# A message-passing layer with gathered neighbour rows: the 25 rows of a tile taken as three parts of nine buffer rows with a running maximum

## What was changed

The two buffers of 25 rows become a ring of three parts of nine rows. GpSimd fills part 0 with nine gathered rows, part 1 with eight and part 2 with eight, and waits before each part until VectorE has reduced what the part held for the tile before. VectorE reduces part 0 into the first row of part 1, part 1 (nine rows with that one) into the first row of part 2, and part 2 into `agg`. For tile n+1 the first reduction stands behind the second layer norm's statistics of tile n, the second one at the end of tile n, behind `unpack_segments` and the mixer's steps; the third one stands where the reduction of all 25 rows stood.

```diff
--- before.py
+++ after.py
@@ -39,6 +39,10 @@
 CAND = S + 1
 TOP = 32
 ROWS = N + 1
+PARTS = (9, 8, 8)
+NPART = len(PARTS)
+PART_ROWS = 9
+FIRST_ROW = [sum(PARTS[:c]) for c in range(NPART)]
 LN_EPS = 1e-5
 BIG = 3.0e38
 TOTAL = B * TILES
@@ -120,6 +124,8 @@
         floor = sb("floor", [P, 2])
         gathered = sb("gathered", [P, 2, S * C])
         agg = sb("agg", [P, C])
+        ring = gathered[:, :, :].rearrange("p s c -> p (s c)")[:, 0:NPART * PART_ROWS * C].rearrange(
+            "p (q c) -> p q c", q=NPART)
         agg_f = sb("agg_f", [P, C])
         x_t = sb("x_t", [P, 2, C])
         xn_t = sb("xn_t", [P, 2, C])
@@ -209,7 +215,7 @@
         lnx_landed = [sem(f"lnx_landed{s}") for s in range(2)]
         table_stored = [sem(f"table_stored{s}") for s in range(2)]
         zero_rows_stored = sem("zero_rows_stored")
-        rows_gathered = [sem(f"rows_gathered{s}") for s in range(2)]
+        rows_gathered = [sem(f"rows_gathered{c}") for c in range(NPART)]
         out_stored = [sem(f"out_stored{s}") for s in range(2)]
         weights_landed = sem("weights_landed")
         slices_landed = sem("slices_landed")
@@ -226,7 +232,7 @@
         neg_a_ready = sem("neg_a_ready")
         adj_used = sem("adj_used")
         indices_ready = sem("indices_ready")
-        gather_free = sem("gather_free")
+        part_free = sem("part_free")
         gathers_begun = sem("gathers_begun")
         agg_ready = sem("agg_ready")
         ln1_var_ready = sem("ln1_var_ready")
@@ -481,7 +487,7 @@
                         sp.dma_start(adj_t[:, :], adj_rows[bass.ds((n + 6) * P, P), :]).then_inc(adj_landed, 16)
 
             over_batches_by_table(sp, pair)
-            sp.wait_ge(gather_free, TOTAL + 2)
+            sp.wait_ge(part_free, NPART * TOTAL + NPART)
             sp.dma_start(out_bias, out_b[0, :].partition_broadcast(P)).then_inc(out_bias_landed, 16)
             for m in range(LEFT, LEFT + 2):
                 load_to_finish(m, m % 2, m // 2 + 1)
@@ -575,14 +581,16 @@
 
                     pool.wait_ge(table_stored[0], 16 * (PAIRS * (b + 1) + 1))
                     pool.wait_ge(table_stored[1], 16 * (PAIRS * (b + 1) + 1))
-                    pool.wait_ge(gather_free, n + 1)
                     pool.wait_ge(indices_ready, n + 1)
-                    pool.sem_inc(gathers_begun, 1)
-                    for k in range(S):
-                        pool.indirect_dma_start(
-                            out=gathered[:, s, k * C:(k + 1) * C], out_offset=None, in_=tables[own],
-                            in_offset=bass.IndirectOffsetOnAxis(ap=indices[:, s, k:k + 1], axis=0),
-                        ).then_inc(rows_gathered[s], 16)
+                    for c in range(NPART):
+                        pool.wait_ge(part_free, NPART * n + c + 1)
+                        pool.sem_inc(gathers_begun, 1)
+                        for j in range(PARTS[c]):
+                            row, k = PART_ROWS - PARTS[c] + j, FIRST_ROW[c] + j
+                            pool.indirect_dma_start(
+                                out=ring[:, c, row * C:(row + 1) * C], out_offset=None, in_=tables[own],
+                                in_offset=bass.IndirectOffsetOnAxis(ap=indices[:, s, k:k + 1], axis=0),
+                            ).then_inc(rows_gathered[c], 16)
 
             over_batches_by_table(pool, pair)
 
@@ -653,7 +661,7 @@
             v.drain()
             v.sem_inc(dve_consts, 1)
 
-            v.sem_inc(gather_free, 2)
+            v.sem_inc(part_free, NPART)
             v.sem_inc(x_free, 1)
             v.sem_inc(swt_kept, 2)
             v.sem_inc(out_ready, 2)
@@ -749,16 +757,28 @@
                 v.wait_ge(swt_kept, m + 3)
                 v.tensor_tensor(norm_sum[:, :], norm_sum[:, :], norm_part[:, s, :], ALU.add).then_inc(norm_used, 1)
 
+            def running_maximum(m, c):
+
+                if c > 0:
+                    v.drain()
+                v.wait_ge(rows_gathered[c], 16 * PARTS[c] * (m + 1))
+                v.tensor_reduce(ring[:, c + 1, 0:C], ring[:, c, :].rearrange("p (k c) -> p c k", k=PART_ROWS), AX_X,
+                                ALU.max).then_inc(part_free, 1)
+
+            running_maximum(0, 0)
+            running_maximum(0, 1)
+            v.drain()
+
             def pair(b, i, prepare, finish, mixing):
                 p = b * PAIRS + i
                 for s in range(2):
                     n = 2 * p + s
 
-                    v.wait_ge(rows_gathered[s], 16 * S * (p + 1))
+                    v.wait_ge(rows_gathered[2], 16 * PARTS[2] * (n + 1))
                     if exists(n + 2):
                         table_indices(s)
-                    v.tensor_reduce(agg[:, :], gathered[:, s, :].rearrange("p (k c) -> p c k", k=S), AX_X, ALU.max
-                                    ).then_inc(gather_free, 1)
+                    v.tensor_reduce(agg[:, :], ring[:, 2, :].rearrange("p (k c) -> p c k", k=PART_ROWS), AX_X, ALU.max
+                                    ).then_inc(part_free, 1)
                     v.drain()
                     v.tensor_scalar(agg_f[:, :], agg[:, :], floor[:, s:s + 1], None, ALU.max).then_inc(agg_ready, 1)
                     ending = to_finish(n, p, s) if finish else []
@@ -796,10 +816,15 @@
                     v.bn_stats(stats2[:, :], x2[:, s, :]).then_inc(x_free, 1)
                     v.drain()
                     v.bn_aggr(mv2[:, :], stats2[:, :]).then_inc(ln2_var_ready, 1)
+                    if exists(n + 1):
+                        running_maximum(n + 1, 0)
                     if exists(n + 4):
                         unpack_segments()
                     if mixing:
                         mix_steps(b, i, s, 2)
+                    if exists(n + 1):
+                        running_maximum(n + 1, 1)
+                        v.drain()
 
             def copy_sums(done):
                 v.drain()
```

## What the kernel has to compute

```python
    # _L0_gnn_ref: S = 25, X is the layer-normed x
    vals, idx = jax.lax.top_k(scores, S)          # scores: -column index where adj != 0, else -inf
    valid = vals > neg_inf
    feats = jax.vmap(lambda x, i: x[i])(X, idx)
    feats = jnp.where(valid[..., None], feats, neg_inf)
    agg = feats.max(axis=2)
    agg = jnp.where((degree <= S)[..., None], jnp.maximum(agg, 0.0), agg)
    out = jax.nn.relu(jnp.einsum('bnf,fo->bno', jnp.concatenate([X, agg], axis=-1), W) + b)

    x = x + _L0_gnn_ref(adj, _layernorm(x, axis=-1), L0_gnn_W, L0_gnn_b)
    x = x + _L0_ffn_ref(_layernorm(x, axis=-1), ...)
```

## Baseline

| what | value |
|---|---|
| time, median of 3 | 4223.28 us (4219.12 to 4224.62) |
| the profiled execution | 4225.85 us, span in the trace 4224.0 us |
| GpSimd busy | 3067.0 us, 73% of the span |
| VectorE busy | 3102.8 us, 73% |
| TensorE matmul busy | 2497.1 us, 59% |
| ScalarE busy | 1708.9 us, 40% |
| L582, the indirect DMAs | 3200 of them, 3055.2 us busy, 955 ns each, 1002.3 us idle before them |
| L760, the maximum over 25 rows | 128 of them, 1402.1 us, 10954 ns each |
| granted TensorE clock, mean | 0.726 of full speed |

### Profiler output for the unedited kernel

How to read it: one execution, slowest core, us unless ns; L and a number is a source line. 1 busy time by engine, 2 the same in 40 slices (tenths; PEclk the granted TensorE clock), 3 DMA queues, 4 the chain that set the end, 5 groups by cost and what they waited for, 6 DMA issues and landing times.

```text
span 4224.0 us, 39680 instructions
## 1 busy us (share of the span) xinstructions
PE 2497.1 (59%) x7792; PEld 1390.7 (33%) x7792; DVE 3102.8 (73%) x5765; ACT 1708.9 (40%) x4940; POOL 3067.0 (73%) x3252
## 2 busy tenths in 40 slices
PE   2444445655567556665566555666556665667568
PEld 1222222332334323342333322333333432334336
DVE  6766768867778767787777877778768877678643
ACT  3443434443344443453444443444434444334220
POOL 6777777777777777777777777777777777777740
PEclk9666667677676777676677777767767776667767
DMA  7555555555555565565555565556555565555533
GB/s 240 170 167 172 164 172 163 162 181 188 174 176 187 188 196 177 174 192 186 176 187 179 181 201 173 177 173 197 186 188 177 174 200 176 177 162 184 166 110 102
DMA packets 342740, 747.27 MB, mean 177 GB/s; under 512 B 73195, under 2 KB 189551, under 8 KB 326128
## 3 DMA queue, kind: packets, MB, share of 16 engines
q0 software_dynamic: 153600, 419.64, 33.2%
q1 hardware_dynamic: 170480, 291.64, 20.2%
q10 hardware_dynamic: 18432, 33.56, 2.1%
HBM read 660.67 MB, written 83.89 MB: 176 GB/s over the span
## 4 chain that ended last, share of the span: by engine, by line
POOL 37%; issue 15%; PE 13%; DVE 13%; ACT 8%; DVEq 8%; DMA 4%; ACTq 1%; POOLq 0%; SPq 0%
POOL sb_gathered L582 37%; DVE sb_agg L760 7%; DVEq L762 6%; DMA sb_gathered<-normed_table,sb_indices 4%; ACT sb_expo L986 2%; ACT sb_mask L977 2%; PE bank L1138 1%; PE bank L1210 1%; PE bank L1149 1%; ACT sb_mask L980 1%; PE bank L1283 1%; PE bank L1267 1%; PE bank L1230 1%; DMA sb_sw_cur<-turned_weights 1%; ACTq L979 1%
## 5 line engine op out<-in xcount | busy, mean ns | idle before, releaser
L582 POOL DMA_INDIRECT sb_gathered<-normed_table,sb_indices x3200 | 3055.2, 955 | 1002.3 <-issue 984.0
L760 DVE TENSOR_REDUCE sb_agg<-sb_gathered 128x256 f32<-128x6400 f32 x128 | 1402.1, 10954 | 7.3 <-DMA sb_gathered<-normed_table,sb_indices 7.3
L1210 PE MATMUL bank<-sb_gnn_w,sb_h_t 128*128 128x256 f32 x1024 | 466.3, 634 | 723.9 <-ACT sb_h_t L1026 723.9
L986 ACT ACTIVATE sb_expo<-bank,sb_head_neg 128x64 f32<-128x64 f32 x1024 | 305.4, 323 | 1447.6 <-DVE sb_head_neg L737 1447.6
L1210 PEld LDWEIGHTS bank<-sb_gnn_w,sb_h_t 128*128 128x128 f32 x1024 | 314.9, 322 | 833.3 <-ACT sb_h_t L1026 766.6
L977 ACT ACTIVATE sb_mask<-sb_adj_t 128x2048 bf16<-128x2048 int32 x128 | 504.7, 3943 | 35.8 <-DMA sb_adj_t<-in_adj 35.8
L1205 PE MATMUL bank<-sb_ident,sb_agg_f 128*128 128x128 f32 x256 | 74.0, 384 | 493.2 <-DVE sb_agg_f L763 493.2
L997 ACT ACTIVATE sb_swt_out<-bank 128x128 f32<-128x128 f32 x512 | 134.9, 278 | 528.4 <-PE bank L1156 528.4
L1159 PE MATMUL bank<-sb_sw,sb_xn 128*128 128x512 f32 x512 | 345.6, 813 | 0.0
L1149 PE MATMUL bank<-sb_mask,sb_pack 128*128 128x256 bf16 x1024 | 191.6, 350 | 220.2 <-ACT sb_mask L980 195.9
L1230 PE MATMUL bank<-sb_wlog,sb_xn_t 128*128 128x512 f32 x512 | 270.2, 653 | 60.6 <-ACT sb_xn_t L1037 60.6
(11 more groups left out here) (198 smaller groups left out, 3631.1 us busy)
## 6 DMA issues: line engine op xcount, KB each, us to landing
sb_adj_t<-in_adj SPq DMA_DIRECT2D x128, 1024.0 KB
sb_gathered<-normed_table,sb_indices POOLq DMA_INDIRECT x3200
turned_weights<-sb_swt_out ACTq DMA_DIRECT2D x128, 256.0 KB, 6.2
sb_sw_cur<-turned_weights SPq DMA_DIRECT2D x112, 256.0 KB, 6.7
sb_x_t<-in_x SPq DMA_DIRECT2D x128, 128.0 KB
sb_xn_t<-normed_table SPq DMA_DIRECT2D x128, 128.0 KB, 6.3
x_rows<-sb_x SPq DMA_DIRECT2D x128, 128.0 KB
sb_ln_x<-in_x SPq DMA_DIRECT2D x112, 128.0 KB
```

The source lines that it names most:

```text
L582: pool.indirect_dma_start(out=gathered[:, s, k * C:(k + 1) * C], out_offset=None, in_=tables[own], in_offset=bass.IndirectOffsetOnAxis(ap= ...
L760: v.tensor_reduce(agg[:, :], gathered[:, s, :].rearrange("p (k c) -> p c k", k=S), AX_X, ALU.max).then_inc(gather_free, 1)
L986: last = nc.scalar.activation(expo[:, cols], bank[5][:, cols], ACT.Exp, bias=head_neg[:, h:h + 1], accum_out=head_sum[:, h:h + 1])
L1210: mm(bank[4][:, 0:C], h_t[:, k, :], wg[:, k, :], start=(k == 0), stop=False)
```

## On the chip

Change in run time: +0.95%.

The changed kernel takes 4262.35 us (median of 4 runs, 4255.75 to 4267.11), the kernel before 4221.2 us beside it (4217.69 to 4224.62). The ratio is 1.0095, with a 95% interval of 1.0082 to 1.0107: 41 us longer. A second measurement of both kernels gave 1.0088 (1.0070 to 1.0107). The profiled execution of the changed kernel has a span of 4265.3 us, against 4224.0 us before.

A forecast was written before the change was run, and what follows sets the result against it. The prediction took GpSimd's indirect DMAs to bound the kernel. Added waits of 64 us, less 18 us of old waits and 7 us of tail, made it 39 us longer: 4262 us, between 4222 and 4300, slower with chance 0.73.

The forecast's parts named there:

- GpSimd bounds the kernel: GpSimd's 3200 indirect DMAs follow each other every 1.25 us, 4000 us in all; time lost by GpSimd does not come back.
- The tail becomes 7 us shorter: Behind the last gather, reducing nine rows should take 4 us instead of 10.94 us.
- 18 us of waits in the kernel before would go: GpSimd's waits for a buffer, 18.3 us in the whole run, would vanish if none were left.
- GpSimd stands 9.2 us before it can fill part 0 for the eighth tile: Sixth tile of seven batches: part 0 comes free after 36.8 us, GpSimd wants it after 27.6 us; 64 us in all.
- VectorE's added work: Two more rows and two more starts add some 1.3 us a tile, covered by VectorE's waits for rows.
- a late release against GpSimd's lead: Part 0 free after 21 us in ordinary tiles, 36.8 us in the sixth, against GpSimd wanting it after 27.6 us.
- The strongest way to the other side: TensorE's late tile comes earlier, waits for part 0 vanish, 18 + 7 us go: 4198 us; chance of faster 0.17.

## Afterwards

### Why the prediction was right

The forecast was 4262 us, slower, because GpSimd, which issues gathers almost without a break, would have to wait for a free part of the ring. The measured time was 4262.35 us, and the cause is that one. That the sum met it so closely is luck: it had misses of 25 and 23 us, which cancelled.

The main cause: the room for gathered rows shrank from two tiles to one, so GpSimd runs at most a tile ahead, and stands wherever VectorE is late by more than a few microseconds. With the same three maxima but two rings, so room for two tiles again, the kernel took 4213.7 us beside 4230.1 us of the kernel before (ratio 0.9961), and GpSimd's waits for VectorE went from 61.6 us to none. The Trainium skill ("Trainium Kernel Development and Optimization", Best Practices) says "Double-buffer for performance"; this run agrees, with 54 to 57 us between one ring and two (by its ratio to the kernel before, the changed kernel would take 4267 to 4270 us on that chip).

Point by point:

- GpSimd bounds the kernel, and time that it loses does not come back: right. Its last gather ended 49.4 us later, after 53.4 us of added waits.
- The tail becomes 7 us shorter, since only nine rows are left to reduce after the last landing: right. The reduction took 6.9 us less; it also began 1.9 us sooner after the last gather, which was not in the sum, and 0.7 us were lost behind it, so the tail became 8.1 us shorter.
- 18 us of waits in the kernel before would go: the term was too large. Each of the 33 waits held the 0.30 us that follow every gather; 8.4 us were real.
- Because the second layer norm's statistics come late in the sixth tile of a batch, GpSimd stands 9.2 us before it can fill part 0 for the eighth tile, seven times, 64 us: the mechanism and the place were right, the size was not. It stood there in six batches (8.1, 5.1, 6.5, 6.8, 7.9 and 3.2 us), and one batch had another wait of 1.0 us: 38.6 us. The second batch has no finished output to add, so VectorE does not wait for TensorE in its sixth tile; there the statistics came 20.9 us after the floor and GpSimd did not stand. In the other six they came 23.2 to 26.9 us after it, not 28.4: VectorE's wait for TensorE was 5.8 us and not 9.7 in the fourth batch, and 2.8 us of these 3.9 fit to the stretch between the statistics of the fifth tile and the floor of the sixth: it took 15.8 us instead of 13.0. That TensorE got on in it is a reading and was not tested.
- The start was missing from the sum, though nothing had shown that it costs nothing. With one ring GpSimd stood 23.0 us before the second tile's rows, until VectorE's setup let it come to the first maximum; with two buffers it had filled the second one meanwhile. With the first tile's two maxima moved into the setup the kernel took 4246.4 us, where the changed kernel would take 4267 to 4270 us on that chip: 21 to 24 us less.
- VectorE's added work (forecast 1.3 us a tile, measured 1.2) is covered by its waits: right, as long as there is room for two tiles. The kernel with two rings has all of it and is faster than the one before.

So 25 us too many for the batches and 23 us too few for the start met; the old waits gave 10 us less than was credited to them, against 4 us less in the indirect DMAs themselves and 1 us more from the tail. So the spans came to stand 41 us apart where 39 were forecast. What carried the direction was the right comparison, a late release against GpSimd's lead; with the wait at the start taken away the kernel was still slower than before (4246.4 against 4230.1 us, ratio 1.0042), so the direction did not hang on the start; what would have carried the size is to count the batches in which the late tile does occur, and to walk through the first tile as well.

The strongest way to the other side, that TensorE's late tile comes earlier by as much as the maximum does, happened in part: the statistics came 24.6 us after the floor instead of 28.4, 3.8 us of the 9.2 in the fourth batch.

### What to carry to other kernels

When buffers are cut, compare for every place where a buffer is released how late that can be with how far ahead the filling engine runs, in the longest tile and not the mean one, and in the setup too, where the consumer may be away for long. Finer parts shorten what is left to do behind the last landing, here by 8 us, but do not replace room for a second tile. Before work is moved to release something earlier, look at what it covered: when the first of the three maxima, 4.1 us, was moved in front of the statistics in the sixth tile of a batch, VectorE waited 4.4 us more for TensorE at the place that the maximum had left, and the kernel took 4287.2 us beside 4267.3 us of the changed one. Moving both early maxima forward in three tiles of a batch cost 53 to 56 us.

### What the runs showed of the hardware

The maximum over nine rows takes 4075 ns for 2304 elements a partition, 1.77 ns an element, and over 25 rows 10954 ns for 6400, 1.71 ns an element, with rows 1 KB apart read across. From these lengths (4062 ns is the mean over all 384 short ones) an estimate for one reduction is 0.19 us and 1.68 ns an element. By it the 1.23 us that three reductions cost more than one are 0.86 us for the two rows more and 0.37 us for two more instructions. The Trainium skill ("VectorE: DVE Perf Modes", Rules for kernel authors) says of this instruction on a hot path "Expect 1×", and the page's Specifications give a clock of 0.96 GHz; at one element a cycle, an estimate from that page would be 2400 ns for nine rows. The measured time is 1.7 times that, and it decides. Another reduction of this kernel (L743), over 512 elements that lie side by side, took 681 ns, of which 0.19 us for the start would leave 1.0 ns an element. It reads TensorE's output memory and not the ring, and no run varied the distance of the rows, so it is open whether that distance makes the difference.

GpSimd's indirect DMAs kept their pace: 955 ns each before and 953 ns after, with VectorE busy for 73% and 76% of the span, and 953 to 956 ns in all traces. Over 3200 of them these 3 ns are up to 10 us of the span.
